# The index searches of a top-2 router, moved behind the next group's last norm on VectorE

## The chip, the cores and the metric

One core of a Trainium2 chip runs the whole kernel. The metric is the device time of one execution in microseconds (us), lower is better; the median of three runs is compared. The engines are named as the profile names them: PE is TensorE's matmuls, PEld its weight loads, DVE is VectorE, ACT is ScalarE, POOL is GpSimd, SP is SyncE.

## The reference: what is computed

One post-norm decoder layer over 32 sequences of 128 tokens with 128 features. Three blocks follow each other, each with a residual and a layer norm:

```
x = layernorm(x + attn(x))               # Hebbian fast-weight block, two inner norms, a gelu feed-forward
x = layernorm(x + cross_attn(x, ctx))    # 16 heads of 8
x = layernorm(x + experts(x))            # router: softmax over 8 experts, the best 2 are kept

logits = einsum('bsh,eh->bse', x, Wr)
top_v, top_i = top_k(softmax(logits), 2)
out = sum over e of  w_e * (gelu(x W1[e] + b1[e]) W2[e] + b2[e])
```

The kernel only does the work of the two chosen experts of a token: it sorts rows by expert into memory and runs dense tiles of 128 rows for one expert each.

## The kernel before

The 32 sequences are worked on in 8 groups of 4 tiles (T = 4, one sequence of 128 tokens is a tile). Each engine has its own program, written out by hand; engines meet at semaphores only, and each runs its own list strictly in order. Groups 0 to 5 are one loop body, group 6 (AG in the code) is the same body written once more with some extra steps, and group 7 is a program of its own, into which the expert tiles are woven; after it come the rest of the 71 expert tiles. The groups are staggered: while group g goes through cross-attention and routing, the Hebbian block of group g+1 is worked out. So one pass of the body ends with the routing of group g and with the third inner norm (LN3 in the code) of group g+1, tile by tile.

The steps around the change, in the order of VectorE's program at the end of `group(g)`:
- `best_experts(g)`: copies the router's logits out of PSUM (lg), takes the eight largest of each row (top8, line 1370), takes the difference of the two best (below, line 1374, from which ScalarE makes the gate), and searches the places of the largest (top_i, line 1377, one search a tile; in the profile each is a MATCH_VALUE_LOAD and a FIND_INDEX8).
- `heb_norm(g + 1, 3)`: the norm of the last tile of the next group's Hebbian sum, written to xn (line 1200). It waits for rstd, which GpSimd works out at line 831.
- `choices(g)`: turns the indices into numbers (top_f, line 1382), a one-hot table (onehot) and their sum (chosen, line 1390).
- `gates(g)` (up to line 1401), `keys_low(g, g + 1)` (low, line 1253, which waits for ScalarE's high), `slots(g)` and the copy to slot_u (line 1560), where the rows of each token go.
- `first_norm(g + 2)`: four more norms, also line 1200, to xn2 (the profile calls it xn).

GpSimd, after the rstd of that last tile, adds two tiles of 128x512 in `group_sum` (xf<-xf,xheb, line 868), and then waits in `rows_chosen(g)` for chosen and slot_u. Then its next pass begins: `first_sum_in` (xbk, line 835), row scatters (line 872), the residual sums, cumg (line 840), and the four rstd of the next cross-attention norm (vare line 828 and rstd line 831), from which VectorE makes xa.

TensorE at the end of a pass: `turn` (line 1814) transposes the four tiles of xn into one bank, `ranks` (lines 2040 to 2048) multiplies chosen with triangular and full ones, and the next pass begins with `first_layer` (line 1819, the feed-forward's first matmuls), which needs ScalarE's copy of the transposed bank (xnT).

```
                best_experts(g)
                heb_norm(g + 1, 3)
                choices(g)
                gates(g)
                keys_low(g, g + 1)
                slots(g)
```

Of the kernel before, what the change touches and what calls it, by code (L numbers as in the profile page):

```python
# [126 lines left out]
def bank_of(g, name):  # L127
    return (BANK_FIRST if g is None else BANK_LAST if is_last(g) else BANK)[name]


def bass_decoder(nc, A):
    ctx = ExitStack()
    with ctx:
# [285 lines left out]
        def filled(eng, g, name):  # L419
            b = bank_of(g, name)  # L420
            eng.wait_ge(full[b], nth(g, name) + 1)
            return bank[b]

        def drained(eng, g, name):
            eng.wait_ge(free[bank_of(g, name)], nth(g, name) + 2)
# [597 lines left out]
        def _(dve):  # L1023
# [339 lines left out]
            def best_experts(g):  # L1363
                b = filled(dve, g, "rl")
                nc.vector.tensor_copy(lg[:, :, :].rearrange("p t e -> p (t e)"), b[:, 0:T * EXP]
                                      ).then_inc(free[bank_of(g, "rl")], 1)
                drained(dve, g, "rl")
                dve.sem_inc(dve_held, 1)
                for t in range(T):
                    ins = nc.vector.max(top8[:, t, :], lg[:, t, :])  # L1370
                ins.then_inc(route_link, 1)
                dve.wait_ge(route_link, g * 6 + 1)
                dve.sem_inc(dve_held, 1)
                nc.vector.tensor_tensor(below[:, :], top8[:, :, 1], top8[:, :, 0], ALU.subtract
                                        ).then_inc(below_ready, 1)
                for t in range(T):
                    ins = nc.vector.max_index(top_i[:, t, :], top8[:, t, :], lg[:, t, :])
                ins.then_inc(route_link, 1)

            def choices(g):  # L1380
                dve.wait_ge(route_link, g * 6 + 2)
                nc.vector.tensor_copy(top_f[:, :, :], top_i[:, :, 0:TOPK]).then_inc(route_link, 1)
                dve.wait_ge(route_link, g * 6 + 3)
                nc.vector.tensor_tensor(
                    onehot[:, :, :, :].rearrange("p t k e -> p (t k) e"),
                    iota_e[:, :].unsqueeze(1).broadcast_to([P, T * TOPK, EXP]),
                    top_f[:, :, :].rearrange("p t k -> p (t k)").unsqueeze(2).broadcast_to(
                        [P, T * TOPK, EXP]), ALU.is_equal).then_inc(route_link, 1)
                dve.wait_ge(route_link, g * 6 + 4)
                nc.vector.tensor_tensor(chosen[:, :, :], onehot[:, :, 0, :], onehot[:, :, 1, :], ALU.add  # L1390
                                        ).then_inc(chosen_ready, 1)
# [105 lines left out]
            def group(g):  # L1497
# [53 lines left out]
                heb_sum(g, g + 1, 3)  # L1551
                heb_norm(g + 1, 2)
# [5 lines that stand above are left out]
# [49 lines left out]
            g = G - 1  # L1607
# [59 lines left out]
            results_of(21)  # L1667
            results_of(22)
            best_experts(g)
            choices(g)  # L1670
            results_of(23)
            pair_in(13)
# [637 lines left out]
```

## Time and profile before

| what | us |
|---|---|
| median of 3 runs (lowest, highest) | 724.18 (723.99, 724.53) |
| the profiled execution's own time | 722.99 |
| its span, first to last instruction | 721.2 |
| busy in the span: PE, DVE, ACT, POOL | 634.6, 482.8, 378.5, 318.8 |

The profiled execution is 1.19 us below the median of the runs, and 1.79 us of it lie outside of the span. Times in the rows are us from the start of the span, and the second number of a row is how long it took. One pass of the loop is about 59.5 us.

### The profile page before, as it was taken

The numbers are of one execution on the slowest core, as the hardware profiler recorded it, in microseconds if no ns is written. First come the engines' busy times: TensorE is split into PE (matmuls) and PEld (weight loads), VectorE is DVE, ScalarE is ACT, GpSimd is POOL, SyncE is SP. The second block draws the span as 40 slices with busy tenths as digits, with TensorE's granted clock in tenths as the row PEclk, the third lists the DMA queues.
The fourth block names the chain that finished last, engine by engine and source line by source line (L and its number), as shares of the span: only waits on it lengthen the run. The fifth ranks groups of instructions, "written<-read, shape, count | busy, mean of one in ns | idle before, by whom it ended". The sixth has DMA issues, their size and how long they took to land.

```text
span 721.2 us, 19716 instructions
## 1 busy us (share of the span) xinstructions
PE 634.6 (88%) x6134; PEld 481.9 (67%) x6134; DVE 482.8 (67%) x1628; ACT 378.5 (52%) x782; POOL 318.8 (44%) x464
## 2 busy tenths in 40 slices
PE   8788988999989999899998999889898898799980
PEld 8674654764765585476476567547688788699870
DVE  5386749778776966866877687687576457233456
ACT  0212275475557547548556654744854654356564
POOL 6204174166147336416514724521454356445465
PEclk8569999999999999999999999999999999899995
DMA  7500000000000000000000000003546345677764
GB/s 267 157 1 15 1 24 16 10 20 15 11 0 26 15 4 26 11 8 23 11 11 0 30 15 0 30 8 124 161 132 175 102 116 165 189 196 210 229 231 146
DMA packets 36140, 52.89 MB, mean 73 GB/s; under 512 B 8552, under 2 KB 19561, under 8 KB 35946
## 3 DMA queue, kind: packets, MB, share of 16 engines
q1 hardware_dynamic: 30936, 42.23, 20.0%
q0 software_dynamic: 4576, 9.53, 3.7%
q8 instruction: 24, 0.39, 0.2%
q10 hardware_dynamic: 578, 0.53, 0.2%
q14 instruction: 26, 0.21, 0.1%
HBM read 40.64 MB, written 12.63 MB: 74 GB/s over the span
## 4 chain that ended last, share of the span: by engine, by line
PE 49%; DVE 17%; issue 12%; POOL 10%; ACT 5%; DMA 4%; SPq 1%; DVEq 1%; POOLq 1%; ACTq 1%
PE bank L1819 9%; PE bank L2144 7%; PE bank L2128 7%; PE bank L1855 4%; POOL rstd L831 3%; ACT mix L623 3%; PE bank L1972 3%; PE bank L1904 3%; PE bank L1984 2%; PE bank L1912 2%; PE bank L1953 2%; PE bank L1992 2%; DVE negmax L1317 2%; PE bank L1742 2%; POOL vare L828 1%
## 5 line engine op out<-in xcount | busy, mean ns | idle before, releaser
L872 POOL DMA_INDIRECT expert_in<-xb_rows,slot_u x72 | 72.8, 1011 | 116.8 <-PE bank L1962 56.0
L1317 DVE TENSOR_REDUCE negmax<-bank 128x4 f32<-128x512 f32 x128 | 79.7, 683 | 7.5 <-PE bank L1953 7.3
L828 POOL TENSOR_SCALAR vare<-mv 128x1 f32<-128x1 f32 (+1 forms) x107 | 23.9, 223 | 129.6 <-DVE mv L1196 129.1
L737 ACT ACTIVATE kT<-bank,w1c 128x128 f32<-128x128 f32 x192 | 54.5, 369 | 49.5 <-PE bank L2128 49.5
L2128 PE MATMUL bank<-xqT,w1c 128*128 128x128 f32 x568 | 77.2, 280 | 3.1 <-DVE xqT L1578 3.1
L623 ACT ACTIVATE mix<-bank 128x512 f32<-128x512 f32 x128 | 66.1, 603 | 21.2 <-PE bank L1972 20.3
L2128 PEld LDWEIGHTS bank<-xqT,w1c 128*128 128x128 f32 x568 | 70.5, 195 | 5.4 <-DVE xqT L1578 3.8
L831 POOL TENSOR_TENSOR rstd<-vare,minus_half 128x1 f32<-128x1 f32 (+1 forms) x107 | 64.6, 604 | 9.4 <-POOL vare L828 1.1
L1819 PE MATMUL bank<-xqT,w_qkv 128*128 128x512 f32 x128 | 64.0, 608 | 0.8 <-ACT xqT L623 0.7
L2144 PE MATMUL bank<-x_all,kT 128*128 x384 | 51.7, 278 | 4.0 <-issue 2.3
L1244 DVE TENSOR_TENSOR hT<-bank,decay 128x512 f32<-128x512 f32 x64 | 41.0, 683 | 19.8 <-PE bank L1855 19.8
L958 POOL DMA_INDIRECT expert_out<-xn,v_sb x36 | 34.9, 970 | 37.4 <-DVE xn L1591 25.1
L2144 PEld LDWEIGHTS bank<-x_all,kT 128*128 128x128 f32 x384 | 46.6, 192 | 5.7 <-issue 5.5
L958 POOL DMA_INDIRECT expert_out<-hebT,v_sb x35 | 33.8, 966 | 33.7 <-DVE hebT L1591 20.2
L623 ACT ACTIVATE hebT<-bank 128x512 f32<-128x512 f32 x32 | 19.1, 596 | 47.8 <-PE bank L1904 47.8
L1855 PE MATMUL bank<-qT,kT 64*128 64x128 f32 x512 | 36.9, 284 | 0.1
L623 ACT ACTIVATE qT<-bank,bg_qk 128x512 f32<-128x512 f32 x32 | 22.0, 688 | 28.4 <-PE bank L1819 28.4
L1819 PEld LDWEIGHTS bank<-xqT,w_qkv 128*128 128x128 f32 x128 | 22.3, 193 | 21.2 <-issue 17.3
L737 ACT ACTIVATE qT<-bank,w1c 128x128 f32<-128x128 f32 x92 | 26.2, 368 | 19.4 <-PE bank L2128 19.4
L1984 PE MATMUL bank<-mix,vpad 128*32 128x128 f32 x1024 | 34.6, 276 | 1.0 <-ACT mix L623 0.7
L1912 PE MATMUL bank<-w_out,hebT 128*128 128x128 f32 x256 | 35.2, 281 | 0.0
L1855 PEld LDWEIGHTS bank<-qT,kT 64*128 64x128 f32 x512 | 31.0, 187 | 5.8 <-issue 3.5
(323 smaller groups left out, 1441.7 us busy)
## 6 DMA issues: line engine op xcount, KB each, us to landing
w1c<-in_w_t SPq DMA_DIRECT2D x71, 258.0 KB, 2.9
v_sb<-expert_in SPq DMA_DIRECT2D x71, 66.0 KB, 2.6
x_all<-in_x SPq DMA_DIRECT2D x4, 512.0 KB, 9.2
xT_all<-in_xT SPq DMA_DIRECT2D x4, 512.0 KB, 9.9
ctxT<-in_ctxT SPq DMA_DIRECT2D x8, 256.0 KB
x_all<-in_w_t SPq DMA_DIRECT2D x1, 2048.0 KB, 7.5
mix<-expert_out SPq DMA_DIRECT2D x4, 512.0 KB, 5.4
back_rows<-expert_out SPq DMA_DIRECT2D x4, 512.0 KB, 4.3
```

The costliest lines, as they stand in the source:

```text
L623: nc.scalar.activation(dst, src_ap, func, scale=scale, **kw).then_inc(free[bank_of(g, name)], 1)
L737: ins = nc.scalar.activation(hx[j % HX][:, c, :], bank[hidden_bank(j)][:, c * P:(c + 1) * P], ACT.Gelu, bias=w1c[j % W1B][:, FF + c:FF + c ...
L831: nc.gpsimd.tensor_tensor(rstd[stage][:, t:t + n], vare[stage][:, t:t + n], minus_half[:, 0:n], ALU.pow).then_inc(rstd_ready[stage], n)
L872: nc.gpsimd.indirect_dma_start(xs[:, :], bass.IndirectOffsetOnAxis(ap=slot_u[:, t, k:k + 1], axis=0), xb_rows[k][:, t, :], None).then_inc( ...
L958: nc.gpsimd.indirect_dma_start(ys[:, :], bass.IndirectOffsetOnAxis(ap=tag[j % ROWS][:, HOME - P:HOME - P + 1].bitcast(U32), axis=0), ysb[j ...
L1317: nc.vector.tensor_reduce(negmax[t % 2][:, i, 28:28 + XC], b[:, :].rearrange("p (c n) -> p c n", c=XC), AX.X, ALU.max, negate=True).then_i ...
L1819: done(g, mm(b[:, :], lhsT, rhs, start=True, stop=True), name)
L1855: ins = mm(halves[r][:, tile(p)], kT[rows, p, tile(t)], qT[rows, p, tile(t)], start=True, stop=True)
L1912: ins = mm(b[:, 0:P], hebT[t % 2][:, p, :], w_out[:, p, :], start=(p == 0), stop=(p == PAIRS - 1))
L1984: ins = mm(b[32 * i:32 * i + 32, tile(c)], vpad[:, t, 4 * c + i, :], pT[t % 2][:, i, c, :], start=True, stop=True)
L2128: ins = mm(bank[hidden_bank(j)][:, c * P:(c + 1) * P], w1c[j % W1B][:, c * P:(c + 1) * P], xtT[j % 4], start=True, stop=True)
L2144: ins = mm(bank[out_bank(j)][:, 0:P], hx[j % HX][:, c, :], w2_t[:, bass.ds(e, 1), c, :].rearrange("p a n -> p (a n)"), start=(c == 0), sto ...
```

## The change

The four index searches leave `best_experts` and become the first thing in `choices`. In groups 0 to 6 the norm of the next group's last tile stands between these two functions, so the searches now come after it. In group 7 nothing stands between them.

```diff
                 nc.vector.tensor_tensor(below[:, :], top8[:, :, 1], top8[:, :, 0], ALU.subtract
                                         ).then_inc(below_ready, 1)
+
+            def choices(g):
                 for t in range(T):
                     ins = nc.vector.max_index(top_i[:, t, :], top8[:, t, :], lg[:, t, :])
                 ins.then_inc(route_link, 1)
-
-            def choices(g):
                 dve.wait_ge(route_link, g * 6 + 2)
                 nc.vector.tensor_copy(top_f[:, :, :], top_i[:, :, 0:TOPK]).then_inc(route_link, 1)
```

On VectorE, at the end of the loop body (the rows with - stand in the kernel before, those with + in the changed one; MAX_INDEX is the search, L1200 the norm of the last tile, the ISA and REGISTER_ALU rows are work of the sequencer):

```order
 L1372 ISA
 L1374 TENSOR_TENSOR below<-top 128x4
-L1377 MAX_INDEX top_i<-top,lg 128x8 x4
 L1200 TENSOR_SCALAR xn<-xheb,mv,rstd 128x128
+L1379 MAX_INDEX top_i<-top,lg 128x8 x4
 L1381 REGISTER_ALU
 L1382 CAST top_f<-top_i 128x8
```

The norm now follows the difference of the two best at once, and the cast of the indices follows the searches at once.

On VectorE, at the same place of group 6, which is written out:

```order
 L1370 MAX top<-lg 128x8 x4
 L1374 TENSOR_TENSOR below<-top 128x4
-L1377 MAX_INDEX top_i<-top,lg 128x8 x4
 L1200 TENSOR_SCALAR xn<-xheb,mv,rstd 128x128
+L1379 MAX_INDEX top_i<-top,lg 128x8 x4
 L1382 CAST top_f<-top_i 128x8
 L1384 TENSOR_TENSOR onehot<-iota_e,top_f 128x64
```

The same exchange of places; the lists of TensorE, ScalarE, GpSimd and SyncE are the same in both kernels.

## Rows read from the trace of the kernel before

**Rows 1.** The page, part 4: shares of the chain that ended last, by engine.
```profile
PE 49%; DVE 17%; issue 12%; POOL 10%; ACT 5%; DMA 4%; SPq 1%; DVEq 1%; POOLq 1%; ACTq 1%
```

**Rows 2.** Timeline of VectorE, end of a pass: start, us, line, operation, tiles.
```profile
152.09 0.17 DVE L1374 TENSOR_TENSOR below<-top 128x4 f32<-128x4 f32 x1
152.18 0.08 DVE L1377 MATCH_VALUE_LOAD top_i<-top,lg 128x8 f32 x1
...
152.73 0.75 DVE L1200 TENSOR_SCALAR xn<-xheb,mv,rstd 128x128 f32<-128x128 f32 x1
153.40 0.16 DVE L1382 CAST top_f<-top_i 128x8 f32<-128x8 uint32 x1
```

**Rows 3.** Timeline of GpSimd over the same stretch.
```profile
151.59 0.56 POOL L831 TENSOR_TENSOR rstd<-vare,minus_half 128x1 f32<-128x1 f32 x1
152.12 1.27 POOL L868 TENSOR_TENSOR xf<-xf,xheb 128x512 f32<-128x512 f32 x1
```

**Rows 4.** All norms of line 1200 to xn from xheb: ns min/median/max.
```profile
L1200 DVE TENSOR_SCALAR xn<-xheb,mv,rstd x32: 314/316/752, 89.7 to 511.3; 128x128 f32<-128x128 f32 x32
```

**Rows 5.** Timeline of VectorE in group 6, the last of the seven such norms.
```profile
511.30 0.75 DVE L1200 TENSOR_SCALAR xn<-xheb,mv,rstd 128x128 f32<-128x128 f32 x1
```

**Rows 6.** Timeline, GpSimd and VectorE: a norm beside another wide addition.
```profile
157.35 1.37 POOL L835 TENSOR_TENSOR xbk<-x_all,b_bk_bc 128x512 f32<-128x512 f32 x1 [3.96 <-DVE slot_u L1560]
...
157.50 1.30 DVE L1200 TENSOR_SCALAR xn<-x,mv,rstd 128x128 f32<-128x128 f32 x1
```

**Rows 7.** Timeline, GpSimd and VectorE: a norm just behind a narrow GpSimd instruction.
```profile
148.14 0.21 POOL L828 TENSOR_SCALAR vare<-mv 128x1 f32<-128x1 f32 x1
...
148.20 0.35 DVE L1200 TENSOR_SCALAR xb_rows<-x,mv,rstd 128x128 f32<-128x128 f32 x1 [0.25 <-POOL rstd L831]
```

**Rows 8.** Timeline of VectorE in group 7, where the cast follows the searches.
```profile
595.94 0.08 DVE L1377 MATCH_VALUE_LOAD top_i<-top,lg 128x8 f32 x1
...
596.61 0.17 DVE L1382 CAST top_f<-top_i 128x8 f32<-128x8 uint32 x1
```

**Rows 9.** Timeline of TensorE, ScalarE and VectorE where one pass meets the next.
```profile
153.90 0.60 ACT L623 ACTIVATE xnT<-bank 128x512 f32<-128x512 f32 x1 [0.79 <-PE bank L1814]
...
154.17 0.18 PE L2040 MATMUL bank<-chosen,tri_b 128*128 128x32 bf16 x1 [0.31 <-DVE chosen L1390]
...
154.41 0.17 DVE L1401 TENSOR_TENSOR xb_rows<-ratio,wrec 128x4 f32<-128x4 f32 x1
...
154.79 3.67 PE L1819 MATMUL bank<-xnT,w_ff 128*128 128x512 f32 x8 [0.28 <-ACT xnT L623]
...
155.11 0.75 DVE L1253 SCALAR_TENSOR_TENSOR low<-bank,bk_col,high 128x512 fp32r<-128x512 f32 x1 [0.53 <-ACT high L632]
```

**Rows 10.** Timeline of three engines, the next pass's cross-attention norm and what follows it.
```profile
162.47 1.05 POOL L840 TENSOR_TENSOR cumg<-gamma,tri 128x512 f32<-128x512 f32 x1
...
163.65 1.12 PE L1824 MATMUL bank<-cumg,after 128*128 128x512 f32 x2
...
165.11 0.18 DVE L1196 BATCH_NORM_AGGREGATE mv<-stats 128x2 f32<-128x6 f32 x1 [0.26 <-DVE stats L1191]
...
166.03 0.21 POOL L828 TENSOR_SCALAR vare<-mv 128x1 f32<-128x1 f32 x1
...
166.60 0.49 PE L1814 MATMUL bank<-ident,xa 128*128 128x128 f32 x3
...
167.38 0.33 PE L1814 MATMUL bank<-ident,xa 128*128 128x128 f32 x1 [0.29 <-DVE xa L1200]
```

**Rows 11.** Timeline of TensorE in group 6, the decay matmuls.
```profile
462.47 1.12 PE L1824 MATMUL bank<-cumg,after 128*128 128x512 f32 x2 [1.32 <-DVE x L1306]
```

**Rows 12.** Timeline of TensorE and ScalarE at the start of group 7.
```profile
515.36 1.88 PE L1819 MATMUL bank<-xnT,w_ff 128*128 128x512 f32 x4
...
515.44 2.53 ACT L623 ACTIVATE hT<-bank,bg_ff 128x512 f32<-128x512 f32 x4
...
521.05 3.84 PE L2001 MATMUL bank<-w_ff,hT 128*128 128x128 f32 x32 [0.70 <-ACT kr L648]
```

## The prediction

> **What bounds the kernel now.** I read the page's part on the chain that ended last first, then the chain itself in order of time, then the timelines of all engines around the end of a pass, and then the same timelines ten microseconds on. The chain is 49% TensorE and 17% VectorE [rows 1], so no single engine is the limit: a delay counts where the chain passes, and it passes the place of the change seven times (groups 0 to 6). There it runs through the difference of the two best, the searches and the last tile's norm on VectorE [rows 2], and on to the transpose of that tile.
>
> The reader should see that the norm, which moves ahead, takes 0.75 us [rows 2], while the median of all 32 norms of its kind is 0.316 us [rows 4]; the largest is 0.752. The reason is GpSimd's addition xf: it runs from 152.12 to 153.39 [rows 3], and the norm ends at 153.48, 0.09 behind it. The last tile's norm takes 0.75 in all seven passes, from the one at 152.73 to the one at 511.30 [rows 2, 5]. A second pair shows the same: the last of the four norms to xn2 starts at 157.50 inside of GpSimd's addition to xbk, takes 1.30 us and ends at 158.80, 0.08 behind that addition's end at 158.72 [rows 6]. So a norm that meets a wide GpSimd addition already under way gets done only when that is over, whenever it was issued.
>
> **What the change moves.** Nothing is added or removed: four searches and one norm change places in each of seven passes, and no wait, transfer or buffer is added.
>
> *The norm.* It needs rstd of the last tile, which is done at 151.59 + 0.56 = 152.15 [rows 3]. The difference of the two best starts at 152.09 and the searches now follow it at 152.18 [rows 2], so the norm can start at about 152.2 in place of 152.73. But GpSimd has nothing to wait for between that rstd and its addition, which starts at 152.12, and so some 0.07 us before the norm. If the norm is blocked, it ends at 153.48 as now: a gain of nothing, and its row becomes about 1.28 us long. If it slips in first, it ends at about 152.2 + 0.32 = 152.5, nearly 1 us earlier. The trace of before has no wide addition with a norm 0.07 us behind it. The nearest row is a norm 0.06 us behind a narrow GpSimd instruction: that one took 0.21 us and the norm 0.35, just 0.03 over the median of rows 4 [rows 4, 7]. Had the norm taken what the two share at its start, the narrow one would have been held up; it was not, so GpSimd gets there first at this distance. I take the norm as blocked.
>
> The Trainium skill says the same more sharply: by "SBUF — State Buffer", section "SBUF: two separate sides", VectorE in a two-port mode and GpSimd share a pair of ports that whichever starts first holds for its whole instruction, and the other one blocks fully. By that rule the norm, second by 0.07 us, gains nothing and the sum below stands; a reading in which only the end of an instruction is blocked would let it slip in and give the first rival's time. The wide additions of the trace agree with the rule, with ends 0.09 and 0.08 us behind theirs; which of two starts 0.07 us apart wins beside one, no row here shows.
>
> *The searches.* Until now they lay wholly under GpSimd's addition: they begin at 152.18, the norm behind them is issued at 152.73 [rows 2], and it could not have finished before 153.48 anyway. That cover is lost. They now start where the cast starts today, at 153.40 [rows 2], and the cast has to wait for the last of them. What the series costs is in group 7, where nothing stands between: first search 595.94, cast 596.61, 0.67 us [rows 8]. So the cast starts at 154.07, and everything behind it on VectorE up to line 1401 is 0.67 us later, chosen among it.
>
> **Where the 0.67 us goes.** Two paths leave chosen.
>
> *VectorE to GpSimd.* Line 1401 moves from 154.41 to 155.08 and ends at 155.25. Behind it low waits 0.53 us for ScalarE until 155.11 [rows 9]; that wait swallows nearly all, and low moves to about 155.2: +0.09. With it move slot_u, GpSimd's next pass, its rstd chain and xa: +0.09.
>
> *TensorE.* ranks moves from 154.17 to 154.84. first_layer starts 0.62 us after ranks and 0.29 us after ScalarE's xnT (153.90 + 0.60 = 154.50) [rows 9]; the loop's jump lies between, so I take ranks as what sets it: 155.46, +0.67. (If xnT set it, it would be about +0.3.) From there TensorE works without a real gap up to the transposes of xa, so these could be 0.67 late. But there it has reserve, because GpSimd is late today: the last tile's mean is ready at 165.11 + 0.18 = 165.29, and GpSimd takes it up at 166.03 [rows 10]. 165.29 + 0.67 = 165.96 is still in time, so xa's last tile moves by the 0.09 of the other path only. On TensorE three transposes start at 166.60 and the fourth at 167.38 after a wait of 0.29 [rows 10]. If nothing on the way gives way, the three start at 167.27 and the fourth, one third of their 0.49 later each, at about 167.60: +0.22. But the decay matmuls start 0.13 behind GpSimd's cumg (162.47 + 1.05 = 163.52, then 163.65) [rows 10] and so wait for it today, which takes some 0.2 out of the 0.67; then the fourth is due by 167.4, hardly late. So a pass loses between 0.09 and 0.22; I take 0.12, near the lower end, because of that wait: five boundaries between loop passes, 5 x 0.12 = 0.60.
>
> *Into group 6.* TensorE waits 1.32 us for VectorE there [rows 11], which covers the 0.67; what VectorE and GpSimd pass on is the 0.09: +0.1.
>
> *Into group 7.* No such reserve. first_layer moves by about 0.6 (no jump back lies before it, so ScalarE's copy sets a little of it today). Its second half ends at 515.36 + 1.88 = 517.24 and the fourth gelu at 515.44 + 2.53 = 517.97, 0.73 later, one such drain: the gelu waits for TensorE. ScalarE then goes on to kr, for which TensorE's second layer waits 0.70 at 521.05 [rows 12]. So 0.6 is passed on whole.
>
> **Sum.** 0.60 + 0.1 + 0.6 = +1.3 us, less what the expert tiles after it may absorb, which I put at 0.1: +1.2. On the profiled execution that is 722.99 + 1.2 = 724.2; on the median, which is 1.19 higher, 724.18 + 1.2 = 725.4.
>
> **The rivals.**
> - *The norm gets in before the addition (faster).* Decided within 0.07 us at 152.12 to 152.2. For it: VectorE may claim what the two share sooner after its start than GpSimd does. Against it: a norm beside a narrow instruction comes second [rows 7], and all wide additions hold it [rows 5, 6]. Then the norm ends near 152.5, the searches run under the addition as before, and the cast comes at about 153.1, 0.3 earlier. The last transpose, xnT, ScalarE's high and low come some 0.8 earlier and with them GpSimd's late chain; the mean, ready 0.3 earlier, does not hold it. Five passes at 0.8, 0.7 into group 6 along the same chain, 0.3 into group 7, where TensorE decides: 5.0 us, 719.2.
> - *The reserve is not there (slower).* If xa follows TensorE and not GpSimd, each boundary passes the whole 0.67. For it: only 0.07 us remain between 165.96 and 166.03. Against it: GpSimd's own 0.09. 5 x 0.67 + 0.1 + 0.6 = 4.1 us: 728.3.
> - *It does nothing.* first_layer follows xnT, so TensorE is only 0.3 late and its reserve takes all, in group 7 too; of low's 0.09 about half comes through six times, 0.3: 724.5. Against it is the 0.29 between xnT's end and first_layer [rows 9].
>
> **Chances.** The forecast (+0.7 to +2.0) 0.60, the norm first 0.14, the reserve missing 0.12, nothing 0.14. 0.2% of 724.18 is 1.45 us, about what can be told from no change. The forecast's middle lies below it, so 0.63 of its 0.60 count as same (0.38) and 0.22 as slower; with the others: faster 0.14, same 0.52, slower 0.34. The range reaches from no change to the missing reserve, 724.0 to 728.4, and leaves out the norm that comes first (0.14); the forecast's own is 724.9 to 726.2.
>
> **What the profile would show.** Norm of the last tile: starts 0.07 after the addition xf, takes about 1.28, ends 0.09 behind it (wrong: 0.32 to 0.4, and the addition longer). Searches: first 0.08 before that end, cast 0.67 after the first. low: its wait of 0.53 nearly gone. ranks 1.45 after the addition's end in place of 0.78; first_layer 0.62 after ranks. In the next pass the wait of 0.29 before the fourth xa transpose nearly gone, and GpSimd's four rstd still end to end. Group 6: the 1.32 wait shorter by about 0.6. Distance of two passes: 59.5 plus 0.1. The prediction is wrong if the norm wins, or if that distance grows by 0.6.

## The result, and the profile after

| | before | changed |
|---|---|---|
| median of 6 runs each (lowest, highest), us | 724.12 (723.59, 724.53) | 734.93 (733.06, 736.24) |
| ratio to before, 95% interval | | 1.0147 [1.0132, 1.0162] |
| the profiled execution's own time, us | 722.99 | 733.56 |
| its span, us | 721.2 | 731.8 |
| TensorE's mean granted clock over the span | 0.958 | 0.941 |

The change makes the kernel 1.5% slower, 10.8 us where I had forecast 1.2. These are rows of the changed kernel at the place of the change, on all engines at the first boundary of two passes; they answer to those of [rows 2, 3, 9].

```profile
152.57 0.17 DVE L1374 TENSOR_TENSOR below<-top 128x4 f32<-128x4 f32 x1
152.60 1.27 POOL L868 TENSOR_TENSOR xf<-xf,xheb 128x512 f32<-128x512 f32 x1
152.66 1.29 DVE L1200 TENSOR_SCALAR xn<-xheb,mv,rstd 128x128 f32<-128x128 f32 x1
...
153.87 0.08 DVE L1379 MATCH_VALUE_LOAD top_i<-top,lg 128x8 f32 x1
...
154.01 0.33 PE L1814 MATMUL bank<-ident,xn 128*128 128x128 f32 x1 [0.64 <-DVE xn L1200]
...
154.54 0.17 DVE L1382 CAST top_f<-top_i 128x8 f32<-128x8 uint32 x1
...
155.33 0.18 PE L2040 MATMUL bank<-chosen,tri_b 128*128 128x32 bf16 x1 [0.99 <-DVE chosen L1390]
...
155.70 0.75 DVE L1253 SCALAR_TENSOR_TENSOR low<-bank,bk_col,high 128x512 fp32r<-128x512 f32 x1
...
155.95 3.67 PE L1819 MATMUL bank<-xnT,w_ff 128*128 128x512 f32 x8 [0.28 <-issue]
```

In these rows everything went as forecast. The norm starts 0.06 us behind GpSimd's addition, takes 1.29 us and ends at 153.95, 0.08 behind it. The searches start 0.08 before its end, the cast 0.67 after the first of them. From the difference of the two best to the ranks it is now 2.76 us; before it was 2.08 (152.09 to 154.17 in [rows 2, 9]). The wait in front of low is gone. What the reader should remember from these rows is the bracket of the ranks: TensorE stands idle for 0.99 us ahead of them, where it was 0.31 [rows 9]. The idle 0.64 ahead of the fourth transpose is the same in both kernels; in the kernel before it is this row:

```profile
153.53 0.33 PE L1814 MATMUL bank<-ident,xn 128*128 128x128 f32 x1 [0.64 <-DVE xn L1200]
```

Such an idle stretch of TensorE at a boundary is called a hole from here on.

One boundary on, the same places on TensorE in the changed kernel:

```profile
212.63 0.49 PE L1814 MATMUL bank<-ident,xn 128*128 128x128 f32 x3
213.76 0.33 PE L1814 MATMUL bank<-ident,xn 128*128 128x128 f32 x1 [0.64 <-DVE xn L1200]
215.08 0.18 PE L2040 MATMUL bank<-chosen,tri_b 128*128 128x32 bf16 x1 [0.99 <-DVE chosen L1390]
...
215.70 5.37 PE L1819 MATMUL bank<-xnT,w_ff 128*128 128x512 f32 x8 [0.28 <-issue]
```

The holes are the same, but the first layer behind them is not: its eight matmuls take 5.37 us, 1.70 more than the 3.67 of the first boundary and of the kernel before [rows 9]. The groups by line, with the shortest, median and longest duration in ns, say it for all 64 of them, first of the kernel before and then of the changed one:

```profile
L1819 PE MATMUL bank<-xnT,w_ff x64: 592/592/697, 95.4 to 516.7; 128*128 128x512 f32 x64
```

```profile
L1819 PE MATMUL bank<-xnT,w_ff x64: 592/593/1089, 96.0 to 526.5; 128*128 128x512 f32 x64
```

A matmul of the same shape and place takes up to 1.09 us. The column that explains it is the granted clock. These are windows of 4 us that begin some 2.4 us behind the difference at each of the seven boundaries of the changed kernel, with line 1819 alone. A row gives the window and its length, then the busy time and number of matmuls and of weight loads, then the granted clock (1.00 is full), then the share and GB/s of the DMA engines.

```profile
155.00:159.00 4.00, 3.05 (x7) 1.44 (x8) 1.00 0.00 0
214.80:218.80 4.00, 3.10 (x4) 1.41 (x5) 0.63 0.00 0
276.20:280.20 4.00, 3.12 (x4) 1.35 (x5) 0.63 0.00 0
337.60:341.60 4.00, 3.06 (x4) 1.37 (x5) 0.64 0.00 0
399.00:403.00 4.00, 3.05 (x4) 1.34 (x5) 0.64 0.00 0
460.50:464.50 4.00, 3.03 (x4) 1.40 (x5) 0.64 0.00 0
522.50:526.50 4.00, 3.24 (x7) 1.36 (x8) 1.00 0.74 188
```

At five of the seven boundaries TensorE runs part of the window at the lower of its two levels, 1.2 GHz in place of 2.4, and gets 4 matmuls done in place of 7. In the kernel before, windows of 4 us at these places show 1.00 at all seven boundaries. The first of them and the last:

```profile
154.00:158.00 4.00, 3.21 (x8) 1.44 (x8) 1.00 0.00 0
...
512.50:516.50 4.00, 3.24 (x7) 1.28 (x8) 1.00 0.73 210
```

The page's own line of the clock, 40 slices of 18 us each, shows nothing of this. This is the line of the changed kernel, and that of the kernel before is the same digit for digit:

```profile
PEclk8569999999999999999999999999999999899995
```

The chain that ended last does give a hint: its share on line 1819 went from 9% to 13%, while GpSimd's fell from 10% [rows 1] to 6%.

```profile
PE 54%; DVE 17%; issue 11%; POOL 6%; ACT 4%; DMA 4%; SPq 3%; DVEq 1%; ACTq 0%; POOLq 0%
PE bank L1819 13%; PE bank L2144 7%; PE bank L2128 6%; PE bank L1855 4%; POOL rstd L831 3%; ACT mix L623 3%; PE bank L1972 3%; PE bank L1904 3%; PE bank L1984 2%; PE bank L1912 2%; PE bank L1953 2%; PE bank L1992 2%; DVE negmax L1317 2%; PE bank L1742 2%; DVE stats L1191 2%
```

The passes, each from one difference of the two best to the next, in us; "low" marks one at whose start the clock fell:

| pass | 0-1 | 1-2 | 2-3 | 3-4 | 4-5 | 5-6 | 6-7 |
|---|---|---|---|---|---|---|---|
| before | 59.53 | 59.44 | 59.52 | 59.46 | 59.59 | 61.01 | 85.20 |
| changed | 59.76 | 61.40 low | 61.46 low | 61.38 low | 61.52 low | 61.94 low | 86.20 |

The one loop pass at full clock is 0.23 us longer, the four with the lower clock 1.92 to 1.96. The differences of the table add up to 9.9 us of the 10.6 between the two spans; 0.47 stand ahead of the first difference, where both kernels are the same, and 0.20 behind the last.

### The profile page after: what moved, and what is told of

Same layout as the page of the kernel before. It is cut to its first block, busy times and chain, and to the rows that moved or that the text cites. A ratio compares the mean times of both kernels' runs of the same rounds, so it can differ in the third digit from the quotient of the medians.

```text
span 731.8 us, 19716 instructions
## 1 busy us (share of the span) xinstructions
PE 642.9 (88%) x6134; PEld 486.2 (66%) x6134; DVE 486.2 (66%) x1628; ACT 380.9 (52%) x782; POOL 319.7 (44%) x464
## 4 chain that ended last, share of the span: by engine, by line
PE 54%; DVE 17%; issue 11%; POOL 6%; ACT 4%; DMA 4%; SPq 3%; DVEq 1%; ACTq 0%; POOLq 0%
PE bank L1819 13%; PE bank L2144 7%; PE bank L2128 6%; PE bank L1855 4%; POOL rstd L831 3%; ACT mix L623 3%; PE bank L1972 3%; PE bank L1904 3%; PE bank L1984 2%; PE bank L1912 2%; PE bank L1953 2%; PE bank L1992 2%; DVE negmax L1317 2%; PE bank L1742 2%; DVE stats L1191 2%
## 5 line engine op out<-in xcount | busy, mean ns | idle before, releaser
L1819 PE MATMUL bank<-xnT,w_ff 128*128 128x512 f32 x64 | 38.0, 748 | 2.5 <-issue 1.6
```

Of the source, the lines that this page charges most:

```text
L1819: done(g, mm(b[:, :], lhsT, rhs, start=True, stop=True), name)
```

## Experiments

**The theory.** The searches behind the norm leave TensorE idle 0.68 us longer at each boundary, and after so much idle time its clock falls to the lower level behind some of the boundaries, at about 1.7 us each. **The rivals:** the delay alone, passed on from pass to pass; and the norm beside GpSimd's addition, in its new place. The experiments ran in three sets, each on a chip of its own; each ratio is against runs of the kernel before on the chip and in the set of its own experiment, with medians of 721.92, 722.62 and 721.70 us in the three sets. Times in us that were expected in the first set start from the 724.12 of the table above, so their ratios are the better measure.

### The hole ahead of the ranks filled

```diff
                 b = take(pe, g, "rank")
+                if not is_last(g):
+                    spin(b, 3)
                 pe.wait_ge(chosen_ready, g + 1)
```

> The changed kernel, with three bf16 matmuls of 512 columns put on TensorE into the ranks' own bank between the fourth transpose and the ranks, in each of the seven passes; nothing waits for them. Theory (clock): the change leaves TensorE idle 0.67 us longer ahead of the ranks, and its granted clock then falls to half behind five of the boundaries, at about 1.7 us each. With the hole filled the clock should stay at full behind them, the first-layer matmuls should be back near 592 ns, and the time should be 725 to 727 us. Rival (delay alone): the 0.67 us are passed on from pass to pass and the clock has nothing to do with what stands in the hole: the time stays at 734 to 736.

Measured: 722.37 us, 1.0009 [0.9989, 1.0029]. On TensorE at the second boundary:

```profile
210.84 0.33 PE L1814 MATMUL bank<-ident,xn 128*128 128x128 f32 x1 [0.64 <-DVE xn L1200]
211.01 0.81 PE L1805 MATMUL bank<-future_b,ident_b 128*128 128x512 bf16 x3
212.07 0.19 PE L2042 MATMUL bank<-chosen,tri_b 128*128 128x32 bf16 x1 [0.26 <-DVE chosen L1390]
...
212.68 3.67 PE L1819 MATMUL bank<-xnT,w_ff 128*128 128x512 f32 x8 [0.25 <-issue]
```

The ranks are as late as in the changed kernel (2.67 us behind the difference), but the eight matmuls of the first layer take 3.67 us again, the clock shows 1.00 at all seven boundaries, and the loop passes are 59.65 to 59.73 us. Three matmuls whose results nobody reads give back nearly the whole loss. The 725 to 727 us expected are ratios of 1.001 to 1.004, and the delay alone would have left 1.013 and more: it does not explain the loss.

### The delay without the exchange

```diff
             def choices(g):
+                if not is_last(g):
+                    for t in range(T):
+                        nc.vector.max_index(again[:, t, :], top8[:, t, :], lg[:, t, :])
```

in the kernel before, `again` being a tile that nobody reads.

> The kernel before, searches ahead of the norm as they were, with four more searches of the same kind behind the norm whose results nobody reads: the ranks come 0.67 us later, as in the changed kernel, while the norm and GpSimd's addition stand as before. Theory (clock): the granted clock falls behind the boundaries here too, and the time is 732 to 737 us. Rival (the order of norm and searches, or the norm beside GpSimd's addition, is what costs): the clock holds, and the time is 724.5 to 726.

Measured: 734.36 us, 1.0181 [1.0147, 1.0215]. The hole ahead of the ranks is 0.85 us here (the ranks come 0.54 later, where I had expected 0.67), the norm stands where it stood before, and the clock fell at the first five boundaries of the profiled execution. The place of the norm is not the cause; that something holds TensorE up ahead of the ranks is. The profiled execution, 729.25 us, is the fastest of four. The slowest, 737.52, is 15.6 us above the kernel before, more than seven falls of 1.7 us make (11.9); where the rest of it lies, no profile shows.

### Half of the searches moved

```diff
-                for t in range(T):
-                    ins = nc.vector.max_index(top_i[:, t, :], top8[:, t, :], lg[:, t, :])
-                ins.then_inc(route_link, 1)
+                for t in range(T // 2):
+                    nc.vector.max_index(top_i[:, t, :], top8[:, t, :], lg[:, t, :])
...
             def choices(g):
+                for t in range(T // 2, T):
+                    ins = nc.vector.max_index(top_i[:, t, :], top8[:, t, :], lg[:, t, :])
+                ins.then_inc(route_link, 1)
```

> Two of the four searches moved behind the norm and two left ahead of it: the ranks come 0.33 us later than before. Theory (clock): it is a step and not a slope, so each boundary either keeps the full clock or loses about 1.7 us; the time is near 724.7 if the hole is still short enough at all of them, near 733 if it is not, and between only by whole boundaries, which the granted clock shows. Rival (delay alone, in proportion): half of the loss, 729 to 730, with every boundary some 0.9 us longer.

Measured: 729.62 us, 1.0110 [1.0078, 1.0142]. By the time in us alone this is what the rival gave (729 to 730, or ratios of 1.007 to 1.008). The windows behind the boundaries decide it (all of TensorE's matmuls in them, then the granted clock):

```profile
151.60:155.60 4.00, 3.69 (x13) 0.61 0.00 0
...
396.40:400.40 4.00, 3.70 (x14) 0.73 0.00 0
457.60:461.60 4.00, 3.70 (x16) 1.00 0.00 0
518.80:522.80 4.00, 3.95 (x18) 1.00 0.78 194
```

The first five boundaries have the lower level and their passes take 61.17 to 61.22 us; the two after them, with the same hole of 0.72 us, keep the full clock. Each loop pass is 1.7 us longer than the 59.5 of the kernel before, not the rival's 0.9: it is a step at a boundary, not a slope.

### A little of the hole filled

```diff
+                if not is_last(g):
+                    spin(b, 1)
```

> The changed kernel with a single bf16 matmul of 512 columns ahead of the ranks in place of three: about 0.2 us of the hole of 0.99 us are filled and near 0.78 are left, beside the 0.64 between the transposes. By the runs so far holes of 0.64 and 0.72 lost the clock at five of seven boundaries and holes of 0.64 and 0.31 at none: if the idle time itself is what counts, the clock falls at some or most boundaries and the time is 1.007 to 1.015 times the kernel before. Rival (any work in the hole will do, however little): the clock holds and the time is 1.000 to 1.004 times.

Measured: 728.20 us (four executions, 724.97 to 733.75), 1.0113 [1.0062, 1.0165]. The profiled one is the fastest of them and shows both cases side by side, TensorE at two boundaries in a row:

```profile
330.81 0.19 PE L2042 MATMUL bank<-chosen,tri_b 128*128 128x32 bf16 x1 [0.69 <-DVE chosen L1390]
...
331.40 3.67 PE L1819 MATMUL bank<-xnT,w_ff 128*128 128x512 f32 x8 [0.24 <-issue]
...
390.44 0.19 PE L2042 MATMUL bank<-chosen,tri_b 128*128 128x32 bf16 x1 [0.68 <-DVE chosen L1390]
...
391.05 5.36 PE L1819 MATMUL bank<-xnT,w_ff 128*128 128x512 f32 x8 [0.25 <-issue]
```

The holes are equal to 0.01 us; behind one, the eight matmuls take 3.67 us, behind the next, 5.36. The pass with the fall is 61.35 us (387.78 to 449.13), the one before it 59.64: a fall costs 1.71 us here. Not just any work in the hole will do.

### The other hole filled

```diff
-                turn(g, "xh3T", LN3, g + 1, xn)
+                turn(g, "xh3T", LN3, g + 1, xn, (0, 0, 0, 10))
```

> The changed kernel, with ten bf16 matmuls of 128 columns between the third and the fourth transpose, where TensorE waits 0.64 us for the last norm in both kernels; the hole of 0.99 us ahead of the ranks stays. Theory A (the idle time of the boundary as a whole): the holes together are then no longer than before, the clock holds, and the time is 1.001 to 1.005 times the kernel before. Theory B (the hole right ahead of the ranks alone): the clock falls as in the changed kernel, and the time is 1.013 to 1.017 times.

Measured: 723.40 us, 1.0020 [1.0002, 1.0038]: theory A.

```profile
210.09 0.72 PE L1805 MATMUL bank<-future_b,ident_b 128*128 128x128 bf16 x10
210.89 0.33 PE L1814 MATMUL bank<-ident,xn 128*128 128x128 f32 x1
212.21 0.18 PE L2040 MATMUL bank<-chosen,tri_b 128*128 128x32 bf16 x1 [0.99 <-DVE chosen L1390]
```

The whole 0.99 is still there ahead of the ranks and the clock holds at all seven boundaries of the profiled execution, with the hole between the transposes filled. So the idle time of a boundary counts together, and the hole that the change made is not bad by itself.

### The addition held until the choices are made

```diff
+                pool.wait_ge(chosen_ready, g + 1)
                 group_sum(g + 1)
                 rows_chosen(g)
```

> The changed kernel, with GpSimd's wide addition held until the choices are made, so that the norm behind the difference has the memory to itself: it should take about 0.32 us in place of 1.29, the fourth transpose should come about 1.0 us earlier, and the ranks about 0.9 us earlier than in the changed kernel and 0.2 earlier than before. Theory (clock): TensorE's hole ahead of the ranks is then no longer than before over all, the clock holds, and the time is 721.5 to 724.5 us. Rival (delay of the chain through GpSimd): the addition now stands ahead of the row transfers and blocks the gates and slots on VectorE, and the time is 726 to 730 with the clock at full.

Measured: 722.69 us, 1.0003 [0.9985, 1.0021]. The clock holds, the norm takes 0.35 us, and the ranks come 1.81 us behind the difference, 0.27 earlier than before. Yet nothing is won. VectorE and GpSimd:

```profile
210.62 1.10 DVE L1402 TENSOR_TENSOR xb_rows<-ratio,wrec 128x4 f32<-128x4 f32 x1
211.63 0.74 DVE L1254 SCALAR_TENSOR_TENSOR low<-bank,bk_col,high 128x512 fp32r<-128x512 f32 x1
```

```profile
210.43 1.27 POOL L868 TENSOR_TENSOR xf<-xf,xheb 128x512 f32<-128x512 f32 x1 [1.82 <-DVE chosen L1391]
```

The addition now catches the last product of the gates: 128x4 elements, 0.17 us in the kernel before [rows 9], take 1.10 and end 0.02 behind it. low is as late as ever, and with it GpSimd's next pass. The loop passes are 59.51 to 59.68 us.

### The addition cut in four

In `group`, GpSimd adds each tile behind its own rstd, so that three of four parts run ahead of the boundary:

```diff
+            def tile_sum(k, t):
+                pool.wait_ge(xf_ready, k + 1)
+                pool.wait_ge(sum_ready[LN3], ln_nth(k, t) + 1)
+                pool.sem_inc(pool_held, 1)
+                ins = nc.gpsimd.tensor_tensor(xsum[:, t, :], xf[:, t, :], xheb[:, t, :], ALU.add)
+                if t == T - 1:
+                    ins.then_inc(xsum_ready, 1)
...
                 ln_scale(LN3, g + 1, 0)
+                tile_sum(g + 1, 0)
                 for t in range(T):
                     ln_scale(LNB, g, t)
-                ln_scale(LN3, g + 1, 1)
-                ln_scale(LN3, g + 1, 2)
-                ln_scale(LN3, g + 1, 3)
-                group_sum(g + 1)
+                for t in range(1, T):
+                    ln_scale(LN3, g + 1, t)
+                    tile_sum(g + 1, t)
```

once in the kernel before and once in the changed one.

> The kernel before, with GpSimd's wide addition cut into four of a tile each, three of which run ahead of the boundary in GpSimd's idle time; 0.32 us are left beside the searches. The norm behind the searches then finds GpSimd done and takes 0.32 us in place of 0.75, the cast starts about 0.35 us earlier, the fourth transpose and the ranks 0.35 to 0.45 earlier. If the chain through VectorE carries a pass, each pass is 0.2 to 0.4 us shorter and the time 0.996 to 0.999 times the kernel before. Rival (GpSimd's gammas, which stand behind the row transfers, carry it): no change, 0.999 to 1.002.

> The changed kernel with the same cut of GpSimd's addition. The norm comes first and shares its time with 0.32 us of GpSimd at most, so it ends about 0.5 us behind the difference in place of 1.38, the fourth transpose comes 0.9 us earlier than in either kernel, and the searches follow it: the ranks come about 2.0 to 2.1 us behind the difference in place of 2.75. Theory (clock): the holes of TensorE are together no longer than before, the clock holds, and the time is 0.995 to 1.001 times the kernel before, so that the change costs nothing once the addition is out of its way. Rival (the searches behind the norm cost something of their own): 1.005 and more.

Measured: 719.05 us, 0.9943 [0.9928, 0.9958], with the order of before, and 718.60 us, 0.9946 [0.9925, 0.9966], with that of the change. Both beat both kernels, and the two cannot be told apart. VectorE with the order of the change at the second boundary, and TensorE:

```profile
209.97 0.17 DVE L1382 TENSOR_TENSOR below<-top 128x4 f32<-128x4 f32 x1
210.08 0.47 DVE L1208 TENSOR_SCALAR xn<-xheb,mv,rstd 128x128 f32<-128x128 f32 x1
...
212.29 0.75 DVE L1261 SCALAR_TENSOR_TENSOR low<-bank,bk_col,high 128x512 fp32r<-128x512 f32 x1
```

```profile
210.29 0.65 PE L1822 MATMUL bank<-ident,xn 128*128 128x128 f32 x4
211.92 0.18 PE L2048 MATMUL bank<-chosen,tri_b 128*128 128x32 bf16 x1 [0.99 <-DVE chosen L1398]
```

Both are faster than expected (0.996 to 0.999 and 0.995 to 1.001). One part of the addition takes 0.46 us where I had expected 0.32, the norm 0.47 beside it; the four transposes run on without a wait, the hole of 0.99 ahead of the ranks is the only one, and the clock holds. low starts 2.32 us behind the difference; before it was 3.02 [rows 2, 9]. The loop passes are 58.94 to 59.01 us. With the order of before they are 59.05 to 59.17: the ranks come earlier there (1.66 us against 1.95), but low, which still waits for ScalarE's high, later (2.60).

### One long hole

The cut kernel with the order of the change, and the four unread searches of the second experiment behind the norm.

> The changed kernel with GpSimd's addition cut in four, and four more searches whose results nobody reads behind the norm: the ranks come some 0.65 us later than with the cut alone, about 2.6 us behind the difference, with one hole of about 1.65 us ahead of them and none between the transposes. Theory (the idle time of the boundary as a whole): as long a hole in one piece as the two of the changed kernel together, so the clock falls behind boundaries, passes with a drop take about 61 us, and the time is 1.006 to 1.014 times the kernel before. Rival (two holes are needed, or the wait for the norm between the transposes is what lowers the clock): the clock holds, passes take 59.2 to 59.7, and the time is 0.997 to 1.002 times.

Measured: 730.02 us, 1.0120 [1.0092, 1.0149].

```profile
210.92 0.65 PE L1825 MATMUL bank<-ident,xn 128*128 128x128 f32 x4
213.11 0.18 PE L2051 MATMUL bank<-chosen,tri_b 128*128 128x32 bf16 x1 [1.53 <-DVE chosen L1401]
```

One hole of 1.53 us and none between the transposes: the clock fell at five of the seven boundaries, the loop passes that begin with a fall take 61.11 to 61.24 us and the one without 59.62. Whether the idle time lies in one piece or two makes no difference that these runs show.

### Both kernels once more

> The changed kernel once more, on the chip of these runs, for its profile beside the others. Theory (clock): half-clock stretches stand behind some of the boundaries again, each pass with one about 1.7 us longer than one without, and 1.013 to 1.017 times the kernel before. Rival (the five drops were an accident of that execution): no drop, and 1.002 to 1.004 times.

> The kernel before once more, on the chip of these runs, for its profile: no half-clock stretch behind any boundary, and passes of 59.4 to 59.6 us, as in the profile shown.

Measured: the changed kernel 733.08 us, 1.0143 [1.0126, 1.0161]; in this execution the clock fell at all seven boundaries. The kernel before: 721.51 us, 1.00 at all seven, loop passes of 59.46 to 59.51 us.

| kernel | idle between transposes + ahead of ranks, us | boundaries with a fall | loop passes without, with a fall, us | ratio |
|---|---|---|---|---|
| before | 0.64 + 0.31 | 0 of 7 | 59.5, none | |
| changed, three matmuls ahead of the ranks | 0.64 + 0.26 | 0 | 59.7, none | 1.0009 |
| changed, ten between the transposes | up to 0.09 + 0.99 | 0 | 59.7 to 59.9, none | 1.0020 |
| changed, addition held | 0 + 0.90 | 0 | 59.5 to 59.7, none | 1.0003 |
| cut, order of before | 0.22 + 0.31 | 0 | 59.1 to 59.2, none | 0.9943 |
| cut, order of the change | 0 + 0.99 | 0 | 59.0, none | 0.9946 |
| changed, one matmul ahead of the ranks | 0.64 + 0.68 | 2 | 59.7, 61.4 | 1.0113 |
| half moved | 0.64 + 0.72 | 5 | none, 61.2 | 1.0110 |
| searches twice | 0.64 + 0.85 | 5 | none, 61.2 to 61.4 | 1.0181 |
| cut, searches twice | 0 + 1.53 | 5 | 59.6, 61.1 to 61.2 | 1.0120 |
| changed | 0.64 + 0.99 | 5 and 7 | 59.8, 61.4 to 61.5 | 1.0147, 1.0143 |

The counts are of single profiled executions, the ratios of all runs.

## Why the prediction was wrong

**The norm: right.** It starts 0.06 us behind the addition (forecast 0.07), takes 1.29 (1.28) and ends 0.08 behind it (0.09). The first rival, the norm getting in first, did not happen. The rule cited from the Trainium skill, "SBUF — State Buffer", section "SBUF: two separate sides", that whichever starts first keeps the shared pair of ports for its whole instruction, agrees with this row. The same section of the Trainium skill counts a VectorE instruction with two inputs in SBUF among those that are shut out beside a GpSimd instruction that reads SBUF, and the product of the gates at 1.10 us is such a one.

**The searches, the cast, the ranks: right.** 0.67 from the first search to the cast; the ranks 1.46 us behind the addition's end (1.45); the first layer 0.62 behind the ranks (0.62). low moved by 0.11 (0.09), its wait gone.

**The reserve ahead of xa: there, but I took too little off it.** I took a loss of 0.12 a pass out of 0.09 to 0.22. The pass at full clock in the changed kernel lost 0.23, and with the clock held by filling the passes lost 0.14 to 0.39. In the former GpSimd took up the last mean 0.14 later behind the difference, and its rstd took 0.67 us in place of 0.56, which I had not counted. One step of that sum is worded wrongly: three transposes one third of 0.49 apart would put the fourth at 167.76, not 167.60. Four without a wait take 0.65 us and one takes 0.33, so they start some 0.11 apart, and the 167.60 and the 0.22 stand. With the clock held the total is near the forecast too: the two kernels in which nearly the whole delay is left and the clock holds are at 1.0009 and 1.0020, or 0.65 and 1.4 us, beside the 1.2 of the forecast. Their intervals reach from -0.8 to 2.7 us, so they bear out that the delay is cheap and no closer size.

**Into group 6 and group 7.** I expected the wait of 1.32 us [rows 11] to be shorter by 0.6. With the hole ahead of the ranks filled it is 0.89, 0.43 less:

```profile
461.10 1.12 PE L1824 MATMUL bank<-cumg,after 128*128 128x512 f32 x2 [0.89 <-DVE x L1306]
```

In the changed kernel the slower first layer uses it up and the row shows no wait, which is why this pass lost only 0.93 us with a fall. In group 7 the second layer's wait for kr [rows 12] is still there at 0.72 (0.70), as forecast:

```profile
530.91 1.27 PE L2001 MATMUL bank<-w_ff,hT 128*128 128x128 f32 x9 [0.72 <-ACT kr L648]
```

It stands 10.88 us behind the difference; before it was 10.39 (510.66 to 521.05), so 0.49 later, where I had 0.6. Of the 1.0 of the whole pass the rest is open: the kernel before itself takes 85.20 in one profile and 85.59 in the other.

**The step that failed** is in the part on TensorE: "From there TensorE works without a real gap up to the transposes of xa, so these could be 0.67 late." I let the matmuls behind the ranks keep their durations. My rows showed 0.31 us of idle time ahead of the ranks, the forecast made it about 1.0, and I priced only the lateness. The idle time itself has a price: behind five of seven boundaries the next matmuls ran at 1.2 GHz. The eight of the first layer then take 5.37 us in place of 3.67, which costs 1.7 us where TensorE has little reserve and 0.7 to 0.9 into group 6, where it has 1.3. 5 falls make 1.7 x 4 + 0.7 to 0.9 = 7.5 to 7.7 us of the 10.6; the delay itself is 0.2 a pass for the loop, and the rest lies in group 7, ahead of the first difference and behind the last. The sentence at the end, that the prediction is wrong if the distance of two passes grows by 0.6, was the right place to look: it grew by 1.9. No rival of mine had it.

Nothing in the trace of before could give the price, since no boundary there shows a fall. But it showed that the clock does move: it is at the lower level in the early stretch of the program (the 5 and the 6 at the head of the page's clock line) and again at the very end (its last digit). The Trainium skill, "TensorE: Matmul & The Clock Gate", section "A second HAM failure mode: psum-queue depth-cycling", tells of a kernel in which short idle times between groups of matmuls made the clock go back and forth between its two levels. This case agrees, with holes of 0.64 and 0.99 us and matmuls of 592 and 1061 ns. By that rule the change was to be feared, and this should have been a rival, with the price of a first layer at half speed for some of its eight matmuls.

**What stays open.** Which boundaries are hit. Holes of the same length to 0.01 us had a fall behind one and none behind the next, and two executions of the changed kernel had five and seven. No run here sets what decides that, but the traces give a lead. Where two boundaries in a row are hit, the falls begin 61.44 us apart in every kernel, although the passes between them take 61.1 to 61.5 us. In the changed kernel five falls in a row lie in the middle of windows that are 61.44 us apart, so that half of each window of 0.40 us is at the lower level. The first, the second and the last (TensorE's matmuls, granted clock):

```profile
215.62:216.02 0.40, 0.32 (x1) 0.75 0.00 0
277.06:277.46 0.40, 0.38 (x1) 0.75 0.00 0
461.38:461.78 0.40, 0.31 (x1) 0.75 0.00 0
```

With half of the searches moved the passes are shorter than that, and the fall begins later behind the difference each time: 3.37, 3.60, 3.82, 4.09 and 4.34 us. Behind the sixth boundary there is none. So the place of a boundary in time seems to count beside the length of its holes. This is argued and not shown, as no run moved that place by itself. It also means that seven boundaries without a fall in one execution prove less than they seem to. For the two kernels with a filled hole the times say more: ten executions take 720.61 to 726.98 us and ten 722.12 to 727.60, beside 720.24 to 724.52 of the kernel before in the same sets. The slowest of them may hold falls, but none is slow enough for five of 1.5 us and more. The spread of the times of one kernel (724.97 to 733.75 us with one matmul filled in) fits a number of falls that changes from run to run, but only profiled executions show the falls.

## What to carry to other kernels

Where a change makes TensorE wait longer, price two things: how late the next matmul is, and at which clock it runs. Read the idle times ahead of the matmuls at the place, sum them, and look at the granted clock in short windows right behind it, since the 40 slices of a page hide a fall of a few us. If the work behind a hole is on the path, a few matmuls that nobody reads can be worth more than what they cover; better is to take the wait away, as the cut addition does, which won about 0.55% with either order.

## What the runs showed of the hardware

- The granted clock falls behind idle time that is made up of holes under 1 us: with 0.64 + 0.99 us at five and seven of seven boundaries in two profiled executions, with 0.64 + 0.31 at none in two. One hole of 1.53 us does the same, at five of seven. Matmuls of 128x512 take 1061 ns at the lower level and 592 at the full one.
- The loss comes in whole steps: passes of 59.7 or 61.4 us in one execution, nothing between. A time in the middle of two theories, as with half of the searches moved, says nothing until the clock of each boundary is read.
- A VectorE product of 128x4 elements takes 1.10 us in place of 0.17 when GpSimd's 128x512 addition has started 0.19 us ahead of it.
- A quarter of that addition, 128x128, takes 0.44 to 0.46 us at each of its 28 places, not a quarter of 1.27.
